# Splitting an fp32 state into bf16 parts by truncation, and GpSimd statistics for four slots at a time

### What is the reference?

```python
# layer 0
h = relu(layernorm(x))
node_support = concat([(A > 0) @ h, (A < 0) @ h])      # A is adj without its diagonal
edge_output  = gru_cell(node_support, h, ...)
node_output  = gru_cell(gat(h, A, A, W, a), h, ...)     # attention, then A @ (h @ W)
x = x + d[:, None] * edge_output + d[:, None] * node_output
# layer 1
h = relu(layernorm(x))
support = h @ weight
rank = cumsum(adj != 0, axis=1); k = minimum(deg, 100); pos = rank - (deg - k)
w = mask * where(pos > 0, 0.5 ** (k - pos), 0)
x = x + w @ support + bias
```

### What does the change do?

The state's parts are taken by truncation instead of rounding: the first part is the upper 16 bits of each fp32 word, read in place by TensorE with a step of two bf16 elements (`h_top`, `h2_top`); GpSimd subtracts it from the state into `rest`, whose upper half, again read in place, is the second part (`rest_top`); one more subtraction writes the third part, packed, into `low_b`. So GpSimd does two operations per split and not four. In the second stage the variance of all four slots of a unit goes through add, power and scale together, once per unit, after the statistics of all four. `dd_t` now lies in `r_t`.

```diff
-GV, GA, GP = 15, 3, 10
+GV, GA, GP = 15, 3, 13
...
-        h2_s = sb("h2_s", [P, RZ], F32)
-        stage_b = sb("stage_b", [P, 8, G], BF16)
+        h2_f = sb("h2_f", [P, 8 * F], F32)
+        rest_f = sb("rest_f", [P, 8 * F], F32)
+        low_b = sb("low_b", [P, 8, F], BF16)
         ident = sb("ident", [P, P], F32)
         later = sb("later", [P, P], BF16)
-        ones = sb("ones", [P, P], BF16)
+        ones = sb("ones", [P, 1], BF16)
...
-        rest = sb("rest", [P, RZ], F32)
-        consts_t = sb("consts_t", [P, 4, 2], F32)
+        consts_t = sb("consts_t", [P, 4, 4], F32)
         r_t = sb("r_t", [P, BANK], F32)
         z_t = sb("z_t", [P, BANK], F32)
         nn_t = sb("nn_t", [P, BANK], F32)
-        dd_t = sb("dd_t", [P, BANK], F32)
+        dd_t = r_t
...
+        rs_t = sb("rs_t", [P, 4], F32)
...
-        c_eps, c_half, c_scale, c_neg = (consts_t[:, n, :] for n in range(4))
+        c_eps, c_half, c_scale, c_neg = (consts_t[:, n, 0:2] for n in range(4))
+        eps_4, half_4, scale_4 = (consts_t[:, n, :] for n in range(3))
+        h2 = h2_f[:, :].rearrange("p (s f) -> p s f", f=F)
+        rest = rest_f[:, :].rearrange("p (s f) -> p s f", f=F)
+        h2_top, rest_top, h_top = (t[:, :].bitcast(BF16).rearrange("p (s f e) -> p s f e", f=F, e=2)[:, :, :, 1]
+                                   for t in (h2_f, rest_f, h_all))
+
...
-                    hs = h[:, it * 2 + k, :]
-                    hi, mid, lo = (stage_b[:, k, n * F:(n + 1) * F] for n in range(PARTS))
-                    base = it * 8 + 4 * k
+                    hs, top = h[:, it * 2 + k, :], h_top[:, it * 2 + k, :]
+                    base = it * 4 + 2 * k
                     pool.wait_ge(h_ready, it * 2 + (k + 1))
-                    pool.tensor_tensor(hi, hs, ones[:, 0:F], ALU.mult).then_inc(staged, 1)
+                    pool.tensor_tensor(rest[:, k, :], hs, top, ALU.subtract).then_inc(staged, 1)
                     pool.wait_ge(staged, base + 1)
-                    pool.tensor_tensor(rest[:, 0:F], hs, hi, ALU.subtract).then_inc(staged, 1)
-                    pool.wait_ge(staged, base + 2)
-                    pool.tensor_tensor(mid, rest[:, 0:F], ones[:, 0:F], ALU.mult).then_inc(staged, 1)
-                    pool.wait_ge(staged, base + 3)
-                    pool.tensor_tensor(lo, rest[:, 0:F], mid, ALU.subtract).then_inc(staged, 1)
+                    pool.tensor_tensor(low_b[:, k, :], rest[:, k, :], rest_top[:, k, :], ALU.subtract).then_inc(staged, 1)
...
-            def norm(g):
-                u, pair = divmod(g, 2)
-                at = unit_slots(u)[2 * pair]
-                own = 4 * (u % 2) + 2 * pair
-                rs, h2v = rs_nm[:, 0, :], h2_s[:, :].rearrange("p (b f) -> p b f", b=2)
-                x1 = xs[:, at:at + 2, :]
-                mean, var = (mean_var[:, 2 * pair:2 * pair + 2, n] for n in range(2))
-                hi, mid, lo = (stage_b[:, own:own + 2, n * F:(n + 1) * F] for n in range(PARTS))
-                rv, one = (t.rearrange("p (b f) -> p b f", b=2) for t in (rest[:, :], ones[:, :]))
+            def norm(u):
+                mean, var = (mean_var[:, :, n] for n in range(2))
 
                 def after(k):
-                    pool.wait_ge(gru_p, g * GP + k)
-
-                pool.wait_ge(gru_v, u * GV + 11 + 4 * pair)
-                pool.tensor_tensor(rs, var, c_eps, ALU.add).then_inc(gru_p, 1)
+                    pool.wait_ge(gru_p, u * GP + k)
+
+                pool.wait_ge(gru_v, (u + 1) * GV)
+                pool.tensor_tensor(rs_t[:, :], var, eps_4, ALU.add).then_inc(gru_p, 1)
                 after(1)
-                pool.tensor_tensor(rs, rs, c_half, ALU.pow).then_inc(gru_p, 1)
-                pool.tensor_tensor(h2v, x1, mean[:, :, None].to_broadcast((P, 2, F)), ALU.subtract).then_inc(gru_p, 1)
-                after(3)
-                pool.tensor_tensor(rs, rs, c_scale, ALU.mult).then_inc(gru_p, 1)
-                pool.tensor_scalar(h2v, h2v, 0.0, None, ALU.max).then_inc(gru_p, 1)
-                after(5)
-                pool.tensor_tensor(h2v, h2v, rs[:, :, None].to_broadcast((P, 2, F)), ALU.mult).then_inc(gru_p, 1)
-                after(6)
-
-                if u >= 2:
-                    pool.wait_ge(weights_used, (g - 4) * 4 + 4)
-                pool.tensor_tensor(hi, h2v, one, ALU.mult).then_inc(gru_p, 1)
-                after(7)
-                pool.tensor_tensor(rv, h2v, hi, ALU.subtract).then_inc(gru_p, 1)
-                after(8)
-                pool.tensor_tensor(mid, rv, one, ALU.mult).then_inc(gru_p, 1)
-                after(9)
-                pool.tensor_tensor(lo, rv, mid, ALU.subtract).then_inc(gru_p, 1)
-
-            for g in range(GROUPS):
-                norm(g)
+                pool.tensor_tensor(rs_t[:, :], rs_t[:, :], half_4, ALU.pow).then_inc(gru_p, 1)
+                after(2)
+                pool.tensor_tensor(rs_t[:, :], rs_t[:, :], scale_4, ALU.mult).then_inc(gru_p, 1)
+                for pair in range(2):
+                    n = 2 * pair
+                    at = unit_slots(u)[n]
+                    own = slice(4 * (u % 2) + n, 4 * (u % 2) + n + 2)
+                    base = 3 + 5 * pair
+                    if u >= 2:
+                        pool.wait_ge(weights_used, 8 * (u - 2) + 4 * pair + 4)
+                    pool.tensor_tensor(h2[:, own, :], xs[:, at:at + 2, :], mean[:, n:n + 2, None].to_broadcast((P, 2, F)),
+                                       ALU.subtract).then_inc(gru_p, 1)
+                    after(base + 1)
+                    pool.tensor_scalar(h2[:, own, :], h2[:, own, :], 0.0, None, ALU.max).then_inc(gru_p, 1)
+                    after(base + 2)
+                    pool.tensor_tensor(h2[:, own, :], h2[:, own, :], rs_t[:, n:n + 2, None].to_broadcast((P, 2, F)),
+                                       ALU.mult).then_inc(gru_p, 1)
+                    after(base + 3)
+                    pool.tensor_tensor(rest[:, own, :], h2[:, own, :], h2_top[:, own, :], ALU.subtract).then_inc(gru_p, 1)
+                    after(base + 4)
+                    pool.tensor_tensor(low_b[:, own, :], rest[:, own, :], rest_top[:, own, :], ALU.subtract).then_inc(gru_p, 1)
+
+            for u in range(UNITS):
+                norm(u)
...
-            pool.wait_ge(gru_p, GROUPS * GP)
+            pool.wait_ge(gru_p, UNITS * GP)
...
-                    dve.wait_ge(gru_p, (2 * u - 1) * GP + 3)
+                    dve.wait_ge(gru_p, (u - 1) * GP + 9)
...
-                    pe.wait_ge(staged, slot * 4 + 4)
+                    pe.wait_ge(staged, slot * 2 + 2)
                 pe.wait_ge(signs_kept, n + 1)
-                for part in range(PARTS):
+                for part, share in enumerate((h_top[:, slot, :], rest_top[:, k, :], low_b[:, k, :])):
                     for q in (2 * half, 2 * half + 1):
                         for c in range(2):
                             at = slot * N + (2 * q + c) * BANK
-                            last = mm(ps[c * F:(c + 1) * F, q, :], stage_b[:, k, part * F:(part + 1) * F],
+                            last = mm(ps[c * F:(c + 1) * F, q, :], share,
                                       signs[:, at:at + BANK].bitcast(FP8), slot == 0 and part == 0)
...
+                    own = 4 * (u % 2) + i
                     for q in range(2):
-                        for part in range(PARTS):
+                        for part, share in enumerate((h2_top[:, own, :], rest_top[:, own, :], low_b[:, own, :])):
                             for c in range(2):
                                 at = (2 * q + c) * BANK
-                                last = mm(ps[c * F:(c + 1) * F, 2 * half + q, :],
-                                          stage_b[:, 4 * (u % 2) + i, part * F:(part + 1) * F],
+                                last = mm(ps[c * F:(c + 1) * F, 2 * half + q, :], share,
                                           place[:, at:at + BANK].bitcast(BF16), (u, i, part) == (0, 0, 0))
...
-                pe.wait_ge(gru_p, GP * (2 * u + 1))
+                pe.wait_ge(gru_p, GP * u + 8)
...
-                pe.wait_ge(gru_p, GP * (2 * u + 2))
+                pe.wait_ge(gru_p, GP * u + 13)
```

More of the change, by code:

```diff
@@ L233, in _ @@
         def _(pool):
-            for ap, value in ((c_eps, EPS), (c_half, -0.5), (c_scale, SCALE), (c_neg, -1.0), (ident[:, :], 1.0),
+            for ap, value in ((eps_4, EPS), (half_4, -0.5), (scale_4, SCALE), (c_neg, -1.0), (ident[:, :], 1.0),
                               (later[:, :], -1.0), (both[:, :], 0.0), (ones[:, :], 1.0), (offdiag[:, :], 1.0),
```

### Where does the old version spend its time?

One profiled execution on the slowest core, in us unless ns is written; L12 is line 12 of the kernel. 1 busy time (PEld: TensorE's weight loads), 2 busy tenths in 40 slices (PEclk: granted clock), 3 DMA queues, 4 the chain that ended last, 5 costly groups with the idle time before them and its releaser, 6 DMA issues.

```text
span 364.0 us, 7517 instructions
## 1 busy us (share of the span) xinstructions
PE 333.7 (92%) x2732; PEld 178.7 (49%) x2734; DVE 270.6 (74%) x629; ACT 257.2 (71%) x256; POOL 195.7 (54%) x378
## 2 busy tenths in 40 slices
PE   1899999999999999999999995679999999998890
PEld 0445455555544445554445574345555545544460
DVE  3357877777777777777776867979999999997331
ACT  4557876867678676767676859728898898989400
POOL 6133644364436343544352000389997999999950
PEclk9999999999999999999999999889999999999996
DMA  7989999999999999999995050020020000000003
GB/s 273 345 327 411 397 369 349 348 349 349 349 349 347 350 348 350 346 348 346 349 350 213 0 119 0 0 59 2 3 59 2 2 2 1 3 2 0 2 13 111
DMA packets 13400, 72.28 MB, mean 199 GB/s; under 512 B 2928, under 2 KB 3504, under 8 KB 5168
## 3 DMA queue, kind: packets, MB, share of 16 engines
q1 hardware_dynamic: 13360, 71.76, 54.1%
HBM read 68.60 MB, written 1.05 MB: 191 GB/s over the span
## 4 chain that ended last, share of the span: by engine, by line
PE 63%; POOL 18%; SPq 4%; issue 4%; DVE 3%; ACT 3%; DMA 2%; POOLq 0%; ACTq 0%
PE ps L766 63%; POOL rs_nm L313 3%; POOL h_s L317 2%; POOL stage_b L330 2%; SPq L203 2%; POOL stage_b L328 2%; POOL stage_b L324 2%; POOL rs_nm L311 2%; POOL rest L326 2%; DMA tiles<-in_adj 2%; POOL h_s L314 1%; POOL h_s L319 1%; POOL rs_nm L316 1%; DVE signs L612 1%; ACT counts L411 1%
## 5 line engine op out<-in xcount | busy, mean ns | idle before, releaser
L361 ACT ACTIVATE signs<-tiles 128x2048 fp8e4<-128x2048 f32 x64 | 121.8, 1904 | 48.3 <-DVE tiles L553 44.8
L766 PE MATMUL ps<-signs,stage_b 128*64 128x512 fp8e4 (+1 forms) x1092 | 133.3, 382 | 0.5 <-POOL stage_b L330 0.3
L766 PE MATMUL ps<-tiles,h 128*64 128x512 f32 x512 | 123.9, 600 | 8.4 <-DVE tiles L553 7.4
L766 PEld LDWEIGHTS ps<-signs,stage_b 128*64 128x64 bf16 x1092 | 72.1, 111 | 73.9 <-issue 35.9
L766 PEld LDWEIGHTS ps<-tiles,h 128*64 128x64 f32 x512 | 43.0, 138 | 50.8 <-issue 43.5
L277 POOL TENSOR_TENSOR stage_b<-h,ones 128x64 bf16<-128x64 f32 x32 | 17.2, 538 | 80.5 <-PE ps L766 78.7
L502 DVE TENSOR_SCALAR signs<-signs 128x1024 uint16<-128x1024 uint16 x64 | 27.2, 425 | 40.5 <-PE ps L766 40.5
L517 DVE TENSOR_TENSOR signs<-room_t,signs 128x1024 uint16<-128x1024 uint16 x64 | 46.8, 731 | 0.0
L612 DVE TENSOR_TENSOR signs<-room_t,signs 128x1024 uint16<-128x1024 uint16 x64 | 46.0, 764 | 0.7 <-ACT room_t L397 0.7
L411 ACT ACTIVATE signs<-signs,flag_off 128x2048 int16<-128x2048 uint8 x20 | 39.5, 1994 | 6.8 <-PE ps L766 4.7
L766 PE MATMUL ps<-counts,stage_b 128*64 128x512 bf16 x228 | 27.9, 394 | 6.0 <-issue 6.0
(11 more groups left out here) (122 smaller groups left out, 378.8 us busy)
## 6 DMA issues: line engine op xcount, KB each, us to landing
tiles<-in_adj SPq DMA_DIRECT2D x64, 1024.0 KB, 4.9
tiles<-tiles SPq DMA_DIRECT2D x16, 128.0 KB, 2.4
out<-xs SPq DMA_DIRECT2D x4, 256.0 KB, 2.1
xs<-in_x SPq DMA_DIRECT2D x1, 960.0 KB, 8.4
cell_w<-in_wie SPq DMA_DIRECT2D x2, 48.0 KB, 7.3
cell_w<-in_whe SPq DMA_DIRECT2D x2, 48.0 KB, 5.9
cell_w<-in_whn SPq DMA_DIRECT2D x2, 48.0 KB, 5.5
xs<-in_x SPq DMA_DIRECT2D x1, 64.0 KB, 2.0
```

The source lines that it names most:

```text
L361: act.activation(signs[:, it * (2 * N) + u * TW:it * (2 * N) + (u + 1) * TW].bitcast(FP8), tiles[:, u * TW:(u + 1) * TW], ACT.Sign, accum_ ...
L766: return pe.matmul(dst, lhsT, rhs, start=start, stop=stop, skip_group_check=True)
```

### How fast was the old version?

| what | us |
|---|---|
| median of 3 runs | 367.58 |
| the profiled execution's own time | 366.77 |
| its span in the profile | 364.0 |
| TensorE busy | 333.7 (92%) |
| VectorE busy | 270.6 (74%) |
| ScalarE busy | 257.2 (71%) |
| GpSimd busy | 195.7 (54%) |

### Did it help?

New time over old: 0.9941, so faster.

The changed kernel took 365.25 us, the median of 20 runs (363.56 to 367.47), beside 367.53 us for the kernel before (20 runs): a ratio of 0.9941 with a 95% interval of 0.9923 to 0.9959, about 2.2 us less. A second set of 12 runs gave 365.62 beside 368.45 us, ratio 0.9929 (0.9902 to 0.9956). The profiled execution of the first set took 365.37 us, with a span of 361.7 us (before: 366.77 and 364.0).

The account below looks back on a forecast made before the run. TensorE was taken to set the time in the last third, GpSimd only just keeping up. Gains of 0.8 us (stage start) and 2.5 (late waits), plus a little for the clock, made about 3.5: 364.0 us, range 361.5 to 367.5.

Parts of the forecast that it names:

- The first stage gives nothing, since TensorE is full there.: First 200 us: TensorE is full and its waits name no staging work, so halving the staging gains nothing.
- The late waits of 2.5 us vanish.: Late second stage: TensorE's four waits for GpSimd's last part vanish, 2.5 us, as a unit costs GpSimd about 9 us.
- The start of the stage gives 0.8 us, and a little more by the slow clock.: Second stage's start, 6.0 us standstill: two conversions go, statistics come 0.45 us later; net 0.5 to 1.0 us gained.
- Four conversions and three small operations fewer are both a relief.: Second stage, each unit: with these gone, GpSimd needs about 9 us instead of 14.4.
- The strongest way to the other side, stepped weight loads that no longer hide: Both stages: stepped loads lose about 5 ns on each of some 1,000, giving about 373 us; chance of slower 0.09.

Follow-up runs that it names:

- changed again: The changed kernel run again unaltered in a later set, beside the kernel before: 365.62 us, ratio 0.9929.
- the slowest one: The kernel before with the statistics of four slots taken together and the rounding conversions kept: 374.07 us, ratio 1.0123.

### Why was the prediction right in direction and near in size?

The forecast was 364.0 us within 361.5 to 367.5, a gain of about 3.5 us; 365.25 us were measured, a gain of 2.2 (2.8 in the repeat, and 2.69 us in the second stage of the traces).

The main cause of the outcome: GpSimd no longer falls behind TensorE. Before, a unit of four slots cost GpSimd 14.4 us against TensorE's 14.3, so in the last three units it took up the statistics 2.0 us after they were ready, and TensorE waited four times, 2.5 us together; with two conversions fewer per pair it takes them up at once (0.08 us), and TensorE waits once, 0.85 us. The stretch that holds the last unit (from the last `to_rows`, where TensorE turns new states into rows, to the last projection) went from 22.33 to 20.45 us, and that is 1.88 of the 2.69 us. With truncation alone, statistics pair by pair, the kernel took 364.13 us beside 369.02 (ratio 0.9858), so this needs nothing of the grouping.

- *The first stage gives nothing, since TensorE is full there.* Right: truncation there alone gave 368.22 beside 369.02 us, ratio 0.9983 with an interval that spans 1, and the stage's length stayed at 199.95 us.
- *The late waits of 2.5 us vanish.* The size held, partly by luck, since the route was another: units 4 to 6 and the last stretch gave 2.58 us, but a wait of 0.85 us stayed, and what made up for it are short delays that the waits of the matmuls do not list. TensorE's weight loads had waited 5.4 us for GpSimd before and 1.3 after in that stage. The chain in the last unit had been put at about 5 us and was 6.63, because three GpSimd instructions met a `weigh` (VectorE making weights from codes, 1.2 us) and took 1.10, 1.05 and 1.26 us, and the time for it had been put at about 8 us and was 5.8 (from GpSimd's first instruction on the statistics at 330.76 us to 336.59, where TensorE wanted the part). A whole unit had been put at about 9 us of GpSimd and took 11.5 from its first to its last instruction (316.67 to 328.17), still enough under TensorE's 14.3.
- *The start of the stage gives 0.8 us, and a little more by the slow clock.* This is the step that failed. The chain from the first statistics to the first part fell from 6.54 to 5.80 us, but it starts 0.45 us later, since it waits for the second pair; the standstill shrank by 0.29 us, and unit 0 as a whole by 0.16. The granted clock in the first 24 matmuls was 0.66 before and 0.64 after, so nothing came back there. The two conversions were worth about the 1.5 us put down for them: with truncation and the statistics pair by pair the chain is 4.94 us, for 6.54 and 6.21 in two profiles with rounding. The mis-sized term is the price of taking four slots' statistics together, put at 0.45 us and a little for the power. It measured 1.32 us: from the start of `to_rows` (TensorE turning the first unit's new states into rows) to the first matmul of the product it is 11.22 us with the grouping and 9.90 without. That is the 0.45; 0.35 because the addition takes 0.55 us and not 0.20; 0.11 for the power (1.33 and 1.22 us); and about 0.4 because the maximum and the multiplication behind them took 0.85 and 0.48 us and not 0.53 and 0.40. Of the two profiles with rounding in this stage one has that first matmul after 11.50 us and the other after 11.17, so even the 0.29 us may be chance.
- *Four conversions and three small operations fewer are both a relief.* Only the conversions were. Grouping alone, with the rounding conversions kept, made the kernel slower: 374.07 beside 369.02 us, ratio 1.0123. It takes three operations from GpSimd's total and lengthens the way from the data to the first part at both places where TensorE stands and waits for it. In the traces the grouping costs the changed kernel 1.32 us at the start of the stage and 0.50 in the last stretch. One more cost comes with it: all four statistics are ready just as VectorE turns to a `weigh`, so GpSimd's addition took 1.10 us in seven of the eight units, where pair by pair its median is 0.20.
- *The strongest way to the other side, stepped weight loads that no longer hide.* It did not happen: 110 ns stepped and 110 ns packed. The Trainium skill, page SBUF — State Buffer, section Door 1: The DMA port swizzle, says that SBUF serves full bandwidth as long as at least two accesses in a row fall into one line of 16 bytes. By that, a step of two bf16 elements (4 bytes) is free, and the trace agrees.

What stays open: the sets of runs differ among each other by about half a per cent for the same second stage (0.9929 and 0.9941 for the changed kernel, 0.9881 for it with rounding put back in the first stage). Most of that is in the kernel before, whose medians are 367.53, 369.02 and 368.45 us in three sets, while those with the changed second stage are 365.25, 365.02 and 365.62. Over the whole run its granted clock was 0.982 in the one execution of the first set that is known, and 0.969 to 0.978 in all forty of the other two; no run says whether that is the cause. The change also lets one VectorE tile share the place of another (`dd_t` in `r_t`), and no run has that alone; TensorE's wait for this tile (2.99 and 3.00 us) and the pace in the middle (14.27 us a unit) stayed as they were.

### What carries over to other kernels?

Where two engines run at nearly the same pace, saving work on the follower pays only where the leader waits: here, at the start of the stage and at the last unit. Judge an operation there by what it does to the chain from the data's arrival to the first part that the leader needs; batching that drops instructions but waits for more input lengthens that chain, and can cost more than it saves. Where parts of a number are needed at lower precision, reading the upper half of each word in place takes the conversion away altogether, and a step of two elements in the weight load cost nothing here.

### What did the hardware show that had not been expected?

- A GpSimd multiplication of 128x4 elements takes 0.20 us alone and 1.05 us when a VectorE `tensor_scalar` of 128x2048 (1.23 us) is under way, an addition of this shape 0.55 us at the least and 1.10 beside such an instruction, and a power of four elements 1.04 and 1.92 us. Short instructions on a critical chain suffer most, since one such meeting costs as much as a large instruction.
- How fast TensorE comes back from the standstill at the start of the second stage varied from profile to profile. In three of them (before, changed, changed again) the first 24 matmuls took 4.0 to 4.2 us at a granted clock of 0.64 to 0.66, in the five others 5.0 to 5.3 us at 0.50 to 0.53, that is nearly all of them at 1.2 GHz. Of the changed kernel and of the slowest one:

```profile
237.80:241.90 4.10, 4.10 (x24) 1.91 (x24) 3.54 (x5) 0.00 (x0) 3.47 (x5) 0.64 0.59 132
```

```profile
241.10:246.30 5.20, 5.20 (x24) 2.20 (x24) 1.91 (x3) 0.00 (x0) 3.71 (x7) 0.50 0.15 35
```

  It does not follow the length of the chain: in the kernel with three more GpSimd subtractions it took 5.73 us from the first statistics to the first `decayed` matmul, in the changed kernel 5.80, and the first had the low clock. So 1.1 us of any one profile can be chance here, to be taken out before two of them are compared.
- One wait of 2.38 us late in the stage was followed by 6 us at 0.72 of the full clock, and the 24 matmuls behind it took 1.7 us more than the same ones in the kernel before (4.30 and 2.61 us from the first start to the next group's). There, waits of 1.14, 1.05 and 0.16 us left the clock at 1.00.
